# Dealing one weight's quantisation anew over the last eight attention steps of a fused attention and feed-forward kernel

## The chip, the cores and the metric

The kernel runs on one core of a Trainium2 chip. Its engines are TensorE (PE in the rows, with PEld for its weight loads), VectorE (DVE), ScalarE (ACT), GpSimd (POOL) and SyncE (SP), which only issues transfers. Each engine works through its own instructions in order, and they wait for each other through semaphores. The metric is the device time of one execution in microseconds (us), less being better.

## What is computed

One launch computes four residual blocks over eight sequences of 128 rows with 512 features. The first block's condition is a paged attention, and the feed-forward behind it multiplies two matrices that are first quantised in blocks of 32 to powers of two times fp8:

```python
def quantize_mx(x2d):
    xb = x2d.reshape(M, K // BLOCK, BLOCK)
    amax = jnp.max(jnp.abs(xb), axis=-1)
    exp = jnp.floor(jnp.log2(jnp.maximum(amax, 1e-38))) - EMAX_E4M3
    scale = jnp.exp2(jnp.clip(exp, -127.0, 127.0))
    q = jnp.clip(xb / scale[..., None], -E4M3_MAX, E4M3_MAX)
    return q.astype(jnp.float8_e4m3fn), scale
...
x = x + _L0_ffn_ref(_L0_cond_ref(x, ...), L0_ffn_weight, L0_ffn_bias)
```

The attention has 32 query heads over 8 key heads, 512 cached keys and 128 new ones; the change concerns only the quantisation of `L0_ffn_weight`, a matrix of 512 by 512, which needs no input of the attention. The three later blocks (expert and low-rank feed-forwards) are as before.

## The kernel before

**The steps.** The attention is 64 steps: eight key heads times eight sequences (`STEPS = NG * NB`). A step k works on three things at once: it scores the four query heads of (head, sequence) number k, turns and multiplies the probabilities of step k - 1 with the values, and adds the output projection of step k - 2 into `acc`. The order of instructions on every engine is written out by hand in a function `step` per engine.

On **TensorE** a step is, in this order: the first half of the query projection for the next step (L1878); the transpose of the new key (L1892), for which the low half of kT (L1509) must be there; the second half of the projection; scores of head 0 (L1636), first and second turn of the last step's probabilities (L1658) around scores of head 1; the key and value projection (L1616); the values' products 0 and 1 (L1671) with a turn between them, scores of head 2, a turn, values 2; the output projection (L1616) into the bank M; the fifth turn, values 3, scores of head 3, transposes of the cached keys (L1955), values 4, transposes of the queries (L1966). Values i wait for the low half of pT number i.

On **VectorE** a step is: normalisation of the last step's fourth head (`rcp`, L1108, and L1115), the low halves of qT (L1437), oT (L1440) and the new key's kT (L1443); *place 0*; the pass over the scores of head 0 (`top`, L1101, which adds the mask and takes the row minimum); pT half 0 (L1091), pass 1, pT half 1, the query's rotation (L1460 to L1465), pT half 2, pass 2, the new value and key, pT half 3, normalisation of head 0, the key's scaling (L1489); *place 1*; the addition of M into acc (L1499), pT half 4, pass 3; *place 2*; the low half of the cached kT (L1509). A pass follows its scores; scores of head h wait for pass h - 1 of the step to be done, an S bank being used by two heads in turn. ScalarE makes each high half, each exponential behind a pass, and normalises two heads. GpSimd makes the low half of vc near the start of a step (L620), issues the gathers of the cached keys (L553), and at some steps of each head makes the low halves of the next weights (wo in the head's second and third steps, L577 and L579).

**The quantisation.** The weight w0 is loaded into `raw`, in four chunks of 128 rows, over the space of a weight that is no longer needed. Over steps 56 to 63 VectorE does one chunk c every two steps, in pieces that `w0_piece(n, place)` calls: `w0_first` (the closing multiply of the chunk before, L1183, then the block exponents, L1134 to L1142, seven small instructions), `w0_scale` (L1146), `w0_exponent` (a mask of bits, L1199), `w0_round` (L1202 and L1203), `w0_back` (a subtraction, L1206), `w0_clamp` (L1209). Nearly all of them write one scratch row, qa or qb, and so follow each other through `link`, a wait for the own instruction just issued. The closing multiply writes w0q, which lies over wo's staging buffer, so the first one waits for GpSimd's last low half of wo:

```python
if c == 1:
    dve.wait_ge(z.wo_lo, REP * NG)
...
if n.k % 2 == 0:
    (w0_first, w0_scale, w0_exponent)[place](c)
else:
    (w0_round, w0_back, w0_clamp)[place](c)
```

The last closing multiply stands near the start of step 64, which has no scores of its own. TensorE turns the finished w0q in step 64 (L1820), behind a long product (`fold`, L1623).

Of the kernel before, what the change touches and what calls it, by code (L numbers as in the profile page):

```python
# [10 lines left out]
ALU = mybir.AluOpType  # L11
# [4 lines left out]
HID = 512  # L16
NB = 8
NG = 8
REP = 4
KC = HID // P  # L20
# [5 lines left out]
STEPS = NG * NB  # L26
# [236 lines left out]
def program(nc, io):  # L263

    with ExitStack() as ctx:
# [4 lines left out]
        def at(name, offset, shape, dt=F32):  # L270

            return nc.alloc_sbuf_tensor_at(name, shape, dt, offset=FIRST + int(offset * KB))
# [3 lines left out]
        def small(name, shape, dt=F32):  # L276
            place = small_at[0]
            size = int(np.prod(shape[1:])) * 4
            small_at[0] += (size + 31) // 32 * 32
            assert small_at[0] <= 19.5 * KB  # L280
            return nc.alloc_sbuf_tensor_at(name, shape, dt, offset=FIRST + place)
# [54 lines left out]
        raw = at("raw", 19.5, [P, KC, HID])  # L336
        qa = at("qa", 27.5, [P, HID])
        qb = at("qb", 29.5, [P, HID])
        w0q = at("w0q", 31.5, [P, KC, HID], BF16)
# [51 lines left out]
        e0 = small("e0", [P, 3, 16])  # L391
# [22 lines left out]
        z = AttentionSems(semaphore)  # L414
        f = FeedForwardSems(semaphore)
# [598 lines left out]
        def _(dve):  # L1014
            linked = [0]

            def link(ins):

                linked[0] += 1
                ins.then_inc(z.setup, 1)  # L1020
                dve.wait_ge(z.setup, linked[0])
# [103 lines left out]
            blocks = lambda ap: ap.rearrange("p (g i) -> p g i", i=32)  # L1125
            word = lambda ap: ap.bitcast(I32)

            def spread(ap, width):
                return ap.rearrange("p (g i) -> p g i", i=1).to_broadcast([P, width // 32, 32])

            def exponents(src, e, width):

                amax, inv, scale = e[:, 0, 0:width // 32], e[:, 1, 0:width // 32], e[:, 2, 0:width // 32]
                link(dve.tensor_reduce(amax, blocks(src), AX, ALU.max, apply_absolute_value=True))  # L1134

                link(dve.tensor_scalar(word(amax), word(amax), 23, None, ALU.logical_shift_right))
                link(dve.tensor_scalar(word(amax), word(amax), 9.0, None, ALU.max))

                dve.tensor_scalar(word(inv), word(amax), -1.0, 262.0, ALU.mult, ALU.add)
                link(dve.tensor_scalar(word(scale), word(amax), -8.0, None, ALU.add))  # L1140
                dve.tensor_scalar(word(inv), word(inv), 23, None, ALU.logical_shift_left)
                link(dve.tensor_scalar(word(scale), word(scale), 23, None, ALU.logical_shift_left))  # L1142

            def scaled(src, s1, e, width):

                link(dve.tensor_tensor(blocks(s1), blocks(src), spread(e[:, 1, 0:width // 32], width), ALU.mult))  # L1146
# [20 lines left out]
            def indices():  # L1167

                dve.wait_ge(f.ids_in, 64)
                link(dve.tensor_copy(identb[:, :], ident[:, :]))  # L1170
                link(dve.tensor_copy(f8[:, :], ids1[:, :]))
                dve.tensor_scalar(rows1[:, :], f8[:, :], float(P), tcols[:, 0:1], ALU.mult, ALU.add)
                link(dve.tensor_copy(f1[:, :], ids2[:, :]))
                dve.tensor_scalar(lora_rows[:, :], f1[:, :], float(R2), tcols[:, 1:2], ALU.mult, ALU.add).then_inc(f.idx_ready, 1)
                link(dve.tensor_copy(f8b[:, :], ids3[:, :]))
                link(dve.tensor_scalar(sel3[:, :], f8b[:, :], tcols[:, 2:3], None, ALU.is_equal))

            def w0_first(c):

                if c:  # L1180
                    if c == 1:
                        dve.wait_ge(z.wo_lo, REP * NG)
                    dve.tensor_tensor(blocks(w0q[:, c - 1, :]), blocks(qa[:, :]), spread(e0[:, 2, :], HID), ALU.mult).then_inc(f.w0_q, 1)  # L1183
                if c < KC:
                    if c == 0:
                        dve.wait_ge(f.w0_in, 16)
                    else:
                        dve.wait_ge(f.w0_q, c)
                    exponents(raw[:, c, :], e0, HID)

            def w0_scale(c):
                if c == 0:
                    dve.wait_ge(z.wkv_lo, 2 * NG)
                scaled(raw[:, c, :], qa[:, :], e0, HID)
                if c == KC - 1:
                    dve.sem_inc(f.w0_read, 1)

            def w0_exponent(c):
                link(dve.tensor_scalar(word(qb[:, :]), word(qa[:, :]), 0x7F800000, None, ALU.bitwise_and))  # L1199

            def w0_round(c):
                link(dve.tensor_scalar(qb[:, :], qb[:, :], 2.0 ** -6, 1.5 * 2.0 ** 20, ALU.max, ALU.mult))  # L1202
                link(dve.tensor_tensor(qa[:, :], qa[:, :], qb[:, :], ALU.add))  # L1203

            def w0_back(c):
                link(dve.tensor_tensor(qa[:, :], qa[:, :], qb[:, :], ALU.subtract))  # L1206

            def w0_clamp(c):
                link(dve.tensor_scalar(qa[:, :], qa[:, :], 448.0, -448.0, ALU.min, ALU.max))  # L1209

            def w0_piece(n, place):

                c = (n.k - (STEPS - 8)) // 2
                if 0 <= c < KC:
                    if n.k % 2 == 0:
                        (w0_first, w0_scale, w0_exponent)[place](c)
                    else:
                        (w0_round, w0_back, w0_clamp)[place](c)

            def wc_lo(k):  # L1220
                dve.wait_ge(f.high, high_part(f"wc{k}"))
# [205 lines left out]
            def step(n, before, prev, cur, nxt):  # L1427
# [2 lines left out]
                    norm(n0, 3)  # L1430
                if n.k == NB:
                    indices()
                if n.k == STEPS:
                    w0_first(KC)
                if cur:
                    wait(dve, z.qt_hi, n.count(1, 1))
                    dve.tensor_tensor(qT[:, 1, :], T[:, 0, :], qT[:, 0, :].bitcast(F32), ALU.subtract).then_inc(z.qt_lo, 1)  # L1437
# [3 lines left out]
                if cur:  # L1441
                    wait(dve, z.kn_hi, n.count(1, 1))
                    dve.tensor_tensor(kT[:, 1, CACHED:KEYS], T[:, 1, 0:P], kT[:, 0, CACHED:KEYS].bitcast(F32),  # L1443
                                      ALU.subtract).then_inc(z.kn_lo, 1)
                    w0_piece(n, 0)
                    top(n, 0)
# [39 lines left out]
                if nxt:  # L1486
                    wait(dve, z.k_mult, n.count(2, 4))
                    wait(dve, z.rms_ready, n.count(1, 2))
                    dve.tensor_scalar(k1[:, :], k1[:, :], rms[:, d, REP:REP + 1], None, ALU.mult).then_inc(z.k_roped, 1)  # L1489
                w0_piece(n, 1)  # L1490
                if n.k == STEPS:
                    wc_lo(0)
# [11 lines left out]
                if cur:  # L1504
                    top(n, 3)
                w0_piece(n, 2)
                if nxt:
                    wait(dve, z.kc_hi, n.count(1, 2))
                    dve.tensor_tensor(kT[:, 1, 0:CACHED], T[:, 1, :], kT[:, 0, 0:CACHED].bitcast(F32),  # L1509
                                      ALU.subtract).then_inc(z.kc_lo, 1)  # L1510
                if n.it is None and n.k <= 0:
                    opening(n)

            run(dve, step)

            wa_lo()
# [17 lines left out]
            for s in range(1, NB):  # L1534
                a, b, c, d = s, s - 1, s - 2, s - 3
# [590 lines left out]
```

## Time and profile before

| | us |
|---|---|
| median of 3 runs | 1444.14 |
| lowest and highest | 1443.32, 1444.25 |
| the profiled execution | 1444.15 |
| its span, first to last instruction | 1442.4 |
| TensorE busy in the span | 1385.3 (96%) |
| VectorE busy | 1159.3 (80%) |
| ScalarE busy | 943.3 (65%) |
| GpSimd busy | 642.8 (45%) |

The profile tells when each instruction of one execution ran, and what ended the idle time in front of it. Its times count from the first instruction, so 1.75 us of the execution lie outside of the span. Busy shares are averages over the whole program; the eight steps in question run from about 995 to 1146 us. The ends of matmuls are modelled, so that a pass of TensorE is best read by the starts of its instructions.

### The profile page before, as it was taken

The numbers are of one execution on the slowest core, as the hardware profiler recorded it, in microseconds if no ns is written. First come the engines' busy times: TensorE is split into PE (matmuls) and PEld (weight loads), VectorE is DVE, ScalarE is ACT, GpSimd is POOL, SyncE is SP. The second block draws the span as 40 slices with busy tenths as digits, with TensorE's granted clock in tenths as the row PEclk, the third lists the DMA queues.
The fourth block names the chain that finished last, engine by engine and source line by source line (L and its number), as shares of the span: only waits on it lengthen the run. The fifth ranks groups of instructions, "written<-read, shape, count | busy, mean of one in ns | idle before, by whom it ended". The sixth has DMA issues, their size and how long they took to land.

```text
span 1442.4 us, 24184 instructions
## 1 busy us (share of the span) xinstructions
PE 1385.3 (96%) x8122; PEld 1192.3 (83%) x8130; DVE 1159.3 (80%) x2776; ACT 943.3 (65%) x2344; POOL 642.8 (45%) x725
## 2 busy tenths in 40 slices
PE   4899999999999999999999999999899899999998
PEld 4688888888888888888888888888788665788876
DVE  7888888888888788888888888888899758788853
ACT  5777777878787777777777787777666534232221
POOL 5544553645464536454654465445532123224201
PEclk9999999999999999999999999999999999999998
DMA  4311211111121112111201121101111352011100
GB/s 148 134 39 30 74 60 30 44 60 60 36 72 39 59 30 74 30 60 30 74 30 63 35 77 59 34 30 59 30 30 33 142 200 88 30 59 45 45 8 22
DMA packets 25500, 83.09 MB, mean 58 GB/s; under 512 B 7184, under 2 KB 8080, under 8 KB 21152
## 3 DMA queue, kind: packets, MB, share of 16 engines
q0 software_dynamic: 13600, 42.48, 9.3%
q1 hardware_dynamic: 11152, 38.90, 7.7%
q8 instruction: 66, 1.08, 0.3%
q14 instruction: 58, 0.48, 0.1%
q10 hardware_dynamic: 624, 0.15, 0.0%
HBM read 79.41 MB, written 2.10 MB: 57 GB/s over the span
## 4 chain that ended last, share of the span: by engine, by line
PE 77%; DVE 13%; ACT 4%; issue 4%; POOL 2%; DMA 0%; DVEq 0%; SPq 0%; POOLq 0%; ACTq 0%
PE M L1616 16%; PE O L1671 13%; PE S L1636 13%; PE M L1878 10%; PE T L1658 8%; PE S L1616 7%; PE T L1966 2%; DVE pT L1091 2%; PE T L1955 1%; PE T L1616 1%; DVE prob L1101 1%; POOL kv_raw L553 1%; ACT pT L706 1%; PE S L1623 1%; PE O L1616 1%
## 5 line engine op out<-in xcount | busy, mean ns | idle before, releaser
L553 POOL DMA_INDIRECT kv_raw<-in_kv,rows x256 | 268.1, 1047 | 125.9 <-issue 63.6
L1101 DVE CUSTOM_DVE_ANT_0 prob<-S,mask,rms 128x640 f32<-128x640 f32 x256 | 225.5, 881 | 107.5 <-PE S L1636 104.9
L1636 PE MATMUL S<-kT,qT 128*128 128x320 f32 x1536 | 274.3, 314 | 1.9 <-DVE qT L1437 1.7
L1636 PEld LDWEIGHTS S<-kT,qT 128*128 128x128 f32 x1536 | 242.3, 189 | 20.5 <-DVE qT L1437 2.8
L620 POOL TENSOR_TENSOR vc<-kv_raw,vc 128x512 fp32r<-128x512 f32 x64 | 83.0, 1297 | 379.3 <-ACT vc L878 379.3
L1671 PE MATMUL O<-pT,vc 128*128 128x512 f32 x768 | 243.0, 424 | 7.3 <-DVE pT L1091 7.0
L706 ACT ACTIVATE pT<-T 128x512 fp32r<-128x512 f32 x320 | 187.1, 585 | 94.9 <-PE T L1658 94.7
L1091 DVE TENSOR_TENSOR pT<-T,pT 128x512 fp32r<-128x512 f32 x320 | 219.3, 686 | 24.8 <-ACT pT L706 23.8
L731 ACT ACTIVATE prob<-prob,nbias 128x640 f32<-128x640 f32 x256 | 211.5, 826 | 26.3 <-DVE nbias L1101 19.3
L1878 PE MATMUL M<-wq,xT 128*128 128x512 f32 x768 | 203.8, 412 | 17.7 <-DVE wq L1032 12.7
L1658 PE MATMUL T<-ident,prob 128*128 128x128 f32 x1280 | 192.9, 273 | 2.1 <-DVE prob L1115 2.1
L1616 PE MATMUL M<-wo,oT 128*128 128x512 f32 x768 | 186.4, 391 | 0.0
L1658 PEld LDWEIGHTS T<-ident,prob 128*128 128x128 f32 x1280 | 160.0, 141 | 21.2 <-DVE prob L1115 2.6
L1878 PEld LDWEIGHTS M<-wq,xT 128*128 128x128 f32 x768 | 137.3, 192 | 46.6 <-DVE xT L1026 17.9
L1616 PEld LDWEIGHTS M<-wo,oT 128*128 128x128 f32 x768 | 144.1, 188 | 32.5
L1671 PEld LDWEIGHTS O<-pT,vc 128*128 128x128 f32 x768 | 125.6, 190 | 24.0 <-DVE pT L1091 13.0
L737 ACT ACTIVATE prob<-prob,rsum 128x640 f32<-128x640 f32 x128 | 105.5, 824 | 42.6 <-DVE rsum L1108 42.6
L1616 PE MATMUL M<-wkv,xT 128*128 128x256 f32 x768 | 108.2, 290 | 3.5 <-ACT qs L886 3.4
L594 POOL TENSOR_TENSOR w<-raw,w 128x512 fp32r<-128x512 f32 x32 | 42.3, 1352 | 135.5 <-ACT w L741 135.5
L1616 PEld LDWEIGHTS M<-wkv,xT 128*128 128x128 f32 x768 | 96.6, 192 | 4.2 <-ACT qs L886 3.9
L944 ACT ACTIVATE kT<-T 128x512 fp32r<-128x512 f32 x64 | 38.2, 597 | 69.4 <-PE T L1955 69.4
L646 POOL TENSOR_TENSOR rms<-msq,neg_half 128x5 f32<-128x5 f32 x64 | 80.0, 1251 | 5.0
(294 smaller groups left out, 2341.4 us busy)
## 6 DMA issues: line engine op xcount, KB each, us to landing
wq_raw<-in_wq SPq DMA_DIRECT2D x8, 1024.0 KB, 4.9
wo_raw<-in_wo SPq DMA_DIRECT2D x8, 1024.0 KB, 4.9
wkv_raw<-in_wkv SPq DMA_DIRECT2D x8, 512.0 KB, 4.4
kv_raw<-in_kv,rows POOLq DMA_INDIRECT x256, 3.0
w_raw<-in_w SPq DMA_DIRECT2D x2, 1024.0 KB, 5.9
res<-in_x SPq DMA_DIRECT2D x8, 256.0 KB, 3.0
we_raw<-in_we SPq DMA_DIRECT2D x2, 1024.0 KB, 5.9
out_x<-osb SPq DMA_DIRECT2D x8, 256.0 KB, 3.0
```

Of the source, the lines that this page charges most:

```text
L553: pool.indirect_dma_start(kv_raw[:, n.par, t, :], None, io["kv"], bass.IndirectOffsetOnAxis(ap=rows[:, n.c, t:t + 1], axis=0))\
L620: pool.tensor_tensor(vc[:, n.par, 1, :, :], kv_raw[:, n.par, :, P:2 * P], vc[:, n.par, 0, :, :].bitcast(F32), ALU.subtract).then_inc(z.v_l ...
L706: act.activation(pT[:, tile_buffer(n, i), 0, :], T[:, i % 2, :], ACT.Copy).then_inc(z.pt_hi, 1)
L731: act.activation(prob[:, n.par, h, :], prob[:, n.par, h, :], ACT.Exp, bias=nbias[:, n.par, h:h + 1], scale=-1.0, accum_out=lsum[:, n.par, ...
L737: act.activation(prob[:, n.par, h, :], prob[:, n.par, h, :], ACT.Copy, scale=rsum[:, n.par, h:h + 1]).then_inc(z.norm_act, 1)
L1091: dve.tensor_tensor(pT[:, tile_buffer(n, i), 1, :], T[:, i % 2, :], pT[:, tile_buffer(n, i), 0, :].bitcast(F32), ALU.subtract).then_inc(z. ...
L1101: dve.tensor_tensor_reduce(prob[:, n.par, h, :].rearrange("p (a k) -> p a k", a=2), S[:, h % 2, :, 0:HALF], mask[:, n.c, :].rearrange("p ( ...
L1616: ins = pe.matmul(out, stationary(a, k), moving(b, k), start=(first and i == 0), stop=(last and i == total - 1))
L1636: ins = pe.matmul(S[:, h % 2, half, 0:HALF], qT[:, a, h * P:(h + 1) * P], kT[:, b, half * HALF:(half + 1) * HALF], start=(a == 0 and b == ...
L1658: ins = pe.transpose(T[:, i % 2, h * P:(h + 1) * P], prob[:, n.par, h, t * P:(t + 1) * P], ident[:, :])
L1671: ins = pe.matmul(O[:, :], v[:, a, :], pT[:, tile_buffer(n, i), b, :], start=(i == 0 and a == 0 and b == 0), stop=(i == NT - 1 and a == 1))
L1878: ins = pe.matmul(M[:, :], xT[:, a, k, b1 * P:(b1 + 1) * P], wq[:, b, k, :], start=(k == 0 and i == 0), stop=(k == KC - 1 and i == 2))
```

## The change

The pieces of the quantisation are dealt to other places of the same eight steps, and two of them to other steps. `w0_first` is split in two: `w0_last(c)`, the closing multiply with the wait for wo, and `w0_first(c)`, the exponents alone. In the even steps (56, 58, 60, 62) place 0 is empty; place 1 holds the closing multiply of the chunk before and the exponents; place 2 the scaling. In the odd steps (57, 59, 61, 63) place 0 holds the mask, place 1 both rounding instructions, place 2 the subtraction and the clamp, and in step 63 the last closing multiply too, which leaves step 64. The arithmetic, its order and the buffers stay the same.

```diff
+            def w0_last(c):
+                if c == 0:
+                    dve.wait_ge(z.wo_lo, REP * NG)
+                dve.tensor_tensor(blocks(w0q[:, c, :]), blocks(qa[:, :]), spread(e0[:, 2, :], HID), ALU.mult).then_inc(f.w0_q, 1)
+
             def w0_first(c):
-
-                if c:
-                    if c == 1:
-                        dve.wait_ge(z.wo_lo, REP * NG)
-                    dve.tensor_tensor(blocks(w0q[:, c - 1, :]), blocks(qa[:, :]), spread(e0[:, 2, :], HID), ALU.mult).then_inc(f.w0_q, 1)
-                if c < KC:
-                    if c == 0:
-                        dve.wait_ge(f.w0_in, 16)
-                    else:
-                        dve.wait_ge(f.w0_q, c)
-                    exponents(raw[:, c, :], e0, HID)
+                if c == 0:
+                    dve.wait_ge(f.w0_in, 16)
+                else:
+                    dve.wait_ge(f.w0_q, c)
+                exponents(raw[:, c, :], e0, HID)
...
                 c = (n.k - (STEPS - 8)) // 2
-                if 0 <= c < KC:
-                    if n.k % 2 == 0:
-                        (w0_first, w0_scale, w0_exponent)[place](c)
-                    else:
-                        (w0_round, w0_back, w0_clamp)[place](c)
+                if not 0 <= c < KC:
+                    return
+                if n.k % 2 == 0 and place == 1:
+                    if c:
+                        w0_last(c - 1)
+                    w0_first(c)
+                if n.k % 2 == 0 and place == 2:
+                    w0_scale(c)
+                if n.k % 2 and place == 0:
+                    w0_exponent(c)
+                if n.k % 2 and place == 1:
+                    w0_round(c)
+                if n.k % 2 and place == 2:
+                    w0_back(c)
+                    w0_clamp(c)
+                    if c == KC - 1:
+                        w0_last(c)
...
-                if n.k == STEPS:
-                    w0_first(KC)
```

## Rows read from the trace of the kernel before

**Rows 1.** Windows, score to score: step 53, then 56, 57, 58, 60, 62.

```profile
core 0: us, PE busy (x) PEld busy (x) DVE busy (x) ACT busy (x) POOL busy (x), PEclk, DMA share, GB/s
943.32:960.46 17.14, 17.14 (x105) 15.24 (x104) 14.01 (x34) 12.68 (x33) 7.11 (x9) 1.00 0.10 32
995.36:1013.13 17.77, 17.39 (x105) 15.29 (x104) 16.44 (x44) 12.67 (x33) 7.03 (x9) 1.00 0.10 30
1013.13:1031.08 17.95, 17.57 (x105) 15.29 (x104) 16.71 (x38) 14.10 (x36) 10.29 (x13) 1.00 0.11 31
1031.08:1055.02 23.94, 20.02 (x105) 17.52 (x104) 17.48 (x46) 13.43 (x35) 9.50 (x13) 0.86 0.07 22
...
1072.98:1092.42 19.44, 17.94 (x106) 15.35 (x104) 18.04 (x45) 12.66 (x33) 7.17 (x9) 1.00 0.09 28
...
1110.40:1128.82 18.42, 15.50 (x94) 13.10 (x92) 17.03 (x43) 12.34 (x33) 2.34 (x3) 1.00 0.45 172
```

**Rows 2.** Waits of TensorE from 990 to 1110 us: total, times, longest.

```profile
PE O L1671 <- DVE pT L1091: 6.9, 8, 3.9
```

**Rows 3.** Timeline of VectorE, ordinary step 53: start, duration, line [idle before, releaser].

```profile
944.59 0.88 DVE L1101 CUSTOM_DVE_ANT_0 prob<-S,mask,rms 128x640 f32<-128x640 f32 x1 [1.34 <-PE S L1636]
...
953.47 0.28 DVE L1489 TENSOR_SCALAR k<-k,rms 128x128 f32<-128x128 f32 x1
954.20 0.69 DVE L1499 TENSOR_TENSOR acc<-M,acc 128x512 f32<-128x512 f32 x1 [0.45 <-PE M L1616]
955.26 0.69 DVE L1091 TENSOR_TENSOR pT<-T,pT 128x512 fp32r<-128x512 f32 x1 [0.38 <-ACT pT L706]
956.36 0.88 DVE L1101 CUSTOM_DVE_ANT_0 prob<-S,mask,rms 128x640 f32<-128x640 f32 x1 [0.41 <-PE S L1636]
...
957.28 0.69 DVE L1509 TENSOR_TENSOR kT<-T,kT 128x512 fp32r<-128x512 f32 x1
```

**Rows 4.** Timeline of TensorE, ordinary step 53: the last values, the key's transpose.

```profile
956.36 0.94 PE L1671 MATMUL O<-pT,vc 128*128 128x512 f32 x3
...
958.97 0.27 PE L1892 MATMUL T<-ident,k 128*128 128x128 f32 x1
```

**Rows 5.** Timeline of VectorE: place 2 of step 56, place 0 of steps 57 and 58.

```profile
1009.84 0.42 DVE L1199 TENSOR_SCALAR qb<-qa 128x512 int32<-128x512 int32 x1
...
1012.98 1.41 DVE L1202 TENSOR_SCALAR qb<-qb 128x512 f32<-128x512 f32 x1
1014.42 0.69 DVE L1203 TENSOR_TENSOR qa<-qa,qb 128x512 f32<-128x512 f32 x1
1015.33 0.88 DVE L1101 CUSTOM_DVE_ANT_0 prob<-S,mask,rms 128x640 f32<-128x640 f32 x1 [0.21 <-DVE qa L1203]
...
1034.88 0.69 DVE L1183 TENSOR_TENSOR w0q<-qa,e 128x512 bf16<-128x512 f32 x1 [3.61 <-POOL wo L579]
...
1037.67 0.88 DVE L1101 CUSTOM_DVE_ANT_0 prob<-S,mask,rms 128x640 f32<-128x640 f32 x1 [0.21 <-DVE e L1142]
```

**Rows 6.** Windows of TensorE: time, busy, granted clock (PEclk), DMA share, GB/s.

```profile
1038.09:1044.92 6.83, 5.70 (x19) 0.50 0.21 64
...
1130.25:1133.67 3.42, 3.42 (x16) 0.50 0.87 219
```

**Rows 7.** Timeline of GpSimd, step 57: vc's low half, first of four wo products.

```profile
1012.81 1.29 POOL L620 TENSOR_TENSOR vc<-kv_raw,vc 128x512 fp32r<-128x512 f32 x1 [8.19 <-ACT vc L878]
...
1026.46 0.74 POOL L577 TENSOR_TENSOR wo<-wo_raw,wo 128x256 fp32r<-128x256 f32 x1 [3.88 <-ACT wo L726]
```

**Rows 8.** Timeline of VectorE: fourth pass of step 62; reciprocal starting step 64.

```profile
1125.53 0.88 DVE L1101 CUSTOM_DVE_ANT_0 prob<-S,mask,rms 128x640 f32<-128x640 f32 x1 [0.41 <-PE S L1636]
...
1144.87 0.16 DVE L1108 RECIPROCAL rsum<-lsum 128x1 f32<-128x1 f32 x1 [0.72 <-ACT prob L731]
```

**Rows 9.** Timeline of TensorE: key's transpose, scores of step 63; first turn of step 64.

```profile
1127.63 0.30 PE L1892 MATMUL T<-ident,k 128*128 128x128 f32 x1 [0.73 <-DVE kT L1509]
1128.82 1.50 PE L1636 MATMUL S<-kT,qT 128*128 128x320 f32 x6 [0.88 <-DVE qT L1437]
...
1145.68 1.09 PE L1658 MATMUL T<-ident,prob 128*128 128x128 f32 x8 [2.15 <-DVE prob L1115]
```

## The prediction

> **What bounds the kernel now.** I looked first at the windows of the steps, cut at the first score matmul of each [rows 1]. An ordinary step, the first row, takes 17.14 us and PE is busy for all of it, so TensorE sets the pace and VectorE is idle for 3.13 us (17.14 - 14.01). From step 56 on, where the quantisation is dealt in, no step keeps 17.14: step 56 takes 17.77, step 57 17.95 (59 and 61 repeat it within 0.03), step 58 23.94, step 60 19.44, step 62 18.42. From the start of step 56 to that of step 62 the rows give 1110.40 - 995.36 = 115.04 us, against 6 x 17.14 = 102.84: **12.2 us of lateness**. The waits of TensorE say who makes it late [rows 2]: eight waits, 6.9 us in all, for VectorE's low half of the turned probabilities (pT), so the values' matmuls stand behind VectorE.
>
> The timeline of VectorE says where. In an ordinary step [rows 3] it waits 1.34 us for the scores ahead of its first pass over them (prob): place 0, just ahead of that pass, has that much to spare. In the quantising steps [rows 5] place 0 holds more: in step 57 it runs from 1012.98 to the pass at 1015.33, 2.35 us; in step 58 it begins with a wait of 3.61 us for GpSimd's low half of wo, and then takes 2.79 us (1034.88 to 1037.67). The part beyond the spare time delays the pass, then the pT halves behind it, then the values. Check: 2.35 less the lateness of step 57, 0.81, leaves 1.5 free, near the 1.34 seen idle. In step 58 the long idle also costs clock: from 1038.09 to 1044.92 the granted clock is 0.50 [rows 6], which is 1.2 of 2.4 GHz, after PE had stood still for 3.9 us, the longest of its waits [rows 2].
>
> **The change, part by part.** All arithmetic stays on VectorE; no DMA moves. What moves is which place a piece lies in.
>
> *Place 0, even steps (56, 58, 60, 62):* the closing multiply and the exponents leave. Place 0 becomes empty, and so does the wait for wo there: GpSimd's last wo product ends just ahead of 1034.88, and place 1 comes some 10.4 us after a step's start (953.7 - 943.32 [rows 1, 3]; about 1041.5 in step 58), so the wait is over before it is asked. Nothing of these steps' lateness at the first pass stays; in the first six steps that clears all 12.2 us except what the odd steps keep and what the later places add, next.
>
> *Place 1, even steps:* multiply and exponents land between the roped key's scaling (L1489) and the addition into acc (L1499). That is not free. Behind it on VectorE are queued acc, the last pT half, and the fourth pass; TensorE's last values wait for that pT half. An ordinary step shows the room [rows 3, 4]: 0.45 us idle ahead of acc, 0.38 us ahead of the last pT half, and that half ends at 955.95 (955.26 + 0.69) where the last values start at 956.36, so 0.41 more: **1.24 us free**. The group costs 2.79 in step 58, with 0.2 of it the pause ahead of the pass, so I take 2.7; step 56 has no multiply, so 2.0 (2.7 less the 0.7 of L1183). So TensorE stalls 0.75 us at the last values in step 56 and 1.45 in 58 and in 60. Bounds: 0 if the last pT half turns out to have more room than one step shows, 1.7 if the whole 2.79 counts and a handover is lost.
>
> *Place 2, even steps:* the scaling (0.7) takes the place of the exponent mask (0.42), ahead of the kT half (L1509). That half ends at 957.97 and the key's transpose starts at 958.97 [rows 3, 4]: 1.0 us of cover, so nothing is paid. Without cover it would be 0.3.
>
> *Place 0, odd steps (57, 59, 61, 63):* one mask in place of two instructions. Its price here has not been seen. Below: 0.42 us, what it takes at place 2. Above: 1.41, what L1202, of the same shape, takes at this very place [rows 5], where GpSimd's vc product runs from 1012.81 for 1.29 us [rows 7]. I take the upper end, for the place is the same: the pass then starts about 0.72 us earlier than before (L1203 with its handover, 1014.42 to 1015.1, goes), and 0.81 of lateness becomes 0.1; with the lower end it becomes 0. The Trainium skill, SBUF — State Buffer, section Who interferes with whom, says that a VectorE instruction in a two-port mode, or with two inputs in SBUF, waits out a GpSimd instruction that reads SBUF. By that rule the mask waits as L1202 does, and the lateness left would be the same 0.1.
>
> *Place 1, odd steps:* L1202 uncontended (0.46) and L1203 (0.7), 1.2 us against 1.24 free: 0, at most 0.1. GpSimd is quiet at that place.
>
> *Place 2, odd steps:* the subtraction (0.73) joins the clamp (0.46): 1.2 us ahead of the kT half, 1.0 of cover: **0.2 us** each. In step 57 GpSimd's four wo products begin at 1026.46 and run back to back, 0.74 each, for about 3 us [rows 7], beside place 2 (some 1027.8). Either instruction may be held by one of them: 0 to 1.5, and I take 0.7 there.
>
> *The end.* Before, step 63 starts its scores late because the kT half (0.73) and the qT half (0.88) come late [rows 9]. In step 62 the fourth pass will come 14.5 us after the start (ordinarily 956.36 - 943.32 = 13.04, plus 1.45), and scores follow 3.3 us behind it as before (1128.82 - 1125.53 [rows 8, 9]), plus 0.3 for the longer place 2: 18.1 for 18.42, 0.3 saved. In step 63 place 2 grows to subtraction, clamp and closing multiply, 1.9 us from 1143.73 (1144.87 less 0.72 of idle and 0.42 of clamp); the reciprocal behind it starts at 1144.87 now, the 0.72 spent on a wait for ScalarE [rows 8], and would start at 1145.65: **0.8 lost**, because the last turn of the probabilities waits for it [rows 9]. The multiply that leaves step 64 gives nothing back: TensorE's long fold follows that turn and covers it. Between 62 and 63 the clock now falls for 3.42 us [rows 6], after 1.6 us of idle; TensorE will idle there for 1.45 + 0.7 + 0.9 or more, so the fall lasts as long (0 added) or as long as that of step 58 (another 3.4 us at half, 1.7 added). I take 0.85.
>
> **Sum.** Lateness left in steps 56 to 61: 0.75 + (0.1 + 0.2 + 0.7) + 1.45 + 0.3 + 1.45 + 0.3 = 5.25, for 12.2: 6.95 saved. The end: + 0.3 - 0.8 - 0.85 = -1.35. Together **5.6 us faster**. The profiled execution took 1444.15 us, a hair from the median of 1444.14, so both give **1438.5 us**.
>
> **The rivals.**
> *A. The later places are hidden.* If the last pT half is not what TensorE waits for, the stalls of 0.75, 1.45, 1.45 and 1.45 (step 62) do not come: 5.1 less, 1433.4. For it: no even step of before shows a stall there. Against it: none of them had more than 0.75 us in place 1, and the spare time is counted from rows.
> *B. The clock falls in the even steps.* A stall of TensorE at the last values, 0.75 to 1.7 us, is followed by a stretch at half clock, as in step 58. From rows: 6.83 us at half costs 3.4. After each of steps 56, 58 and 60 that is 10.2, and with 0.85 more after 62, 1449.5: **slower**. It decides once two of the three fall so. For it: 1.6 us of idle brought the clock down between 62 and 63. Against it: PE idles 1.5 in step 60 of before (19.44 - 17.94), in pieces, and its row keeps clock 1.00. The Trainium skill, TensorE: Matmul & The Clock Gate, section on HAM oscillation, describes such a loop, in which each burst behind a gap starts at the low clock; by it the time would be that of this rival.
> *C. Port and queue.* VectorE's moved pieces are held by GpSimd more than I take: the mask and both pieces of place 2 at 0.7 to 1.0 more in steps 57, 59 and 61: some 2.5 us, 1441.
> *D. Nothing much.* VectorE was busy 18.04 and 16.7 us in an even and an odd step; if its sum and not its order sets the pace, only the wait of 3.61 leaves, and a new wait of like length at place 1 would take that too: 1444. Against it: its ordinary 14.01 with 3.5 of even pieces is 17.5, well under 19.44.
>
> **How the numbers follow.** Forecast 0.58, A 0.10, B 0.05, C 0.17, D 0.10. No change means within 0.2%, 2.9 us, about what a measurement of this kernel can tell: 1441.3 to 1447.0. Forecast, A and 0.12 of C lie below it: 0.80 faster; the rest of C, and D: 0.15 the same; B: 0.05 slower. The range leaves out the far half of A, B and most of D: 1434.5 to 1442.0.
>
> **What would show it.** Right: step 58 falls from 23.94 to about 18.6 with clock 1.00 and no wait for wo; steps 57, 59 and 61 come to 17.4 or so; in steps 58 and 60 TensorE's longest wait is at the fifth value product, for pT, 1.45 us; L1199 takes about 1.4 in odd steps; the reciprocal ahead of the last turn starts later behind L1183. Wrong: even steps at 17.2 (A), half clock inside steps 56 to 61 (B), L1206 or L1209 above 0.9 beyond step 57 (C), VectorE without idle time in every step (D).

## The result, and the profile after

The changed kernel takes **1438.72 us** (median of 8 runs, 1437.46 to 1440.37), the kernel before 1444.2 in the same comparison (8 runs, 1443.05 to 1446.29): a ratio of 0.9962, interval 0.9953 to 0.997. That is 5.5 us faster, and 1438.5 was forecast. The profiled execution of the changed kernel took 1439.96 us with a span of 1438.2.

First the windows of the changed kernel, cut as before at the first scores of each step, for all of steps 56 to 63; the last one ends at the first turn of step 64.

```profile
core 0: us, PE busy (x) PEld busy (x) DVE busy (x) ACT busy (x) POOL busy (x), PEclk, DMA share, GB/s
995.50:1013.00 17.50, 17.39 (x105) 15.29 (x104) 15.77 (x43) 12.70 (x33) 7.10 (x9) 1.00 0.10 31
1013.00:1030.97 17.97, 17.50 (x105) 15.19 (x104) 17.05 (x39) 14.10 (x36) 10.84 (x13) 1.00 0.11 31
1030.97:1052.15 21.18, 19.07 (x105) 16.41 (x104) 17.38 (x46) 13.32 (x35) 10.00 (x13) 0.92 0.08 25
1052.15:1069.51 17.36, 17.29 (x106) 15.16 (x104) 15.47 (x37) 12.70 (x33) 7.06 (x9) 1.00 0.10 32
1069.51:1087.83 18.32, 17.48 (x105) 15.25 (x104) 16.85 (x46) 12.68 (x33) 7.18 (x9) 1.00 0.09 30
1087.83:1105.39 17.56, 17.51 (x105) 15.20 (x104) 16.64 (x39) 12.67 (x33) 7.34 (x9) 1.00 0.10 31
1105.39:1123.11 17.72, 15.10 (x93) 13.04 (x91) 16.11 (x44) 12.68 (x33) 2.35 (x3) 0.99 0.47 179
1123.11:1140.12 17.01, 14.20 (x72) 11.95 (x72) 13.56 (x29) 8.48 (x16) 4.20 (x4) 0.90 0.46 150
```

Set against the forecast, step by step (us; the first two columns from [rows 1, 9] and the prediction's terms):

| step | before | forecast | after |
|---|---|---|---|
| 56 | 17.77 | 17.9 | 17.50 |
| 57 | 17.95 | 18.1 | 17.97 |
| 58 | 23.94 | 18.6 | **21.18** |
| 59, 61 | 17.96, 17.98 | 17.4 each | 17.36, 17.56 |
| 60 | 19.44 | 18.6 | 18.32 |
| 62 | 18.42 | 18.1 | 17.72 |
| 63 | 16.86 | 18.5 | 17.01 |

The eight steps fall from 150.3 us to 144.6, by 5.7, where the forecast's terms make 5.6. But two of them are well off it: step 58 is 2.6 longer than forecast, and step 63 is 1.5 shorter. The rest of the execution, outside these steps, is 1.5 longer in this profile, 1.4 of it behind the last turn of the probabilities, which stands at the start of step 64.

The waits of TensorE in steps 56 to 61 (stretch 990 to 1105 us; total, times, longest) have shrunk from eight for pT of 6.9 us [rows 2] to these:

```profile
PE O L1680 <- DVE pT L1091: 2.9, 2, 2.1
PE T L1901 <- DVE kT L1518: 0.5, 1, 0.5
```

The long one is in step 58, at the last values, and it costs clock as well: behind it TensorE is granted half clock for 3.40 us, and two more stretches of that length follow, one around the start of step 63 and one around the last turn (time, busy, granted clock, DMA share, GB/s; 0.50 is 1.2 of 2.4 GHz):

```profile
1047.60:1051.00 3.40, 3.40 (x12) 0.50 0.00 0
1122.70:1126.10 3.40, 2.99 (x12) 0.50 0.63 124
1139.70:1143.10 3.40, 2.98 (x10) 0.50 0.02 5
```

What step 58 waits for stands in VectorE's timeline of its place 1 (L1181 is the closing multiply, L1134 the first of the exponents' instructions, L1508 the addition into acc):

```profile
1042.48 0.29 DVE L1498 TENSOR_SCALAR k<-k,rms 128x128 f32<-128x128 f32 x1 [1.18 <-POOL rms L646]
1042.68 0.69 DVE L1181 TENSOR_TENSOR w0q<-qa,e 128x512 bf16<-128x512 f32 x1
1043.40 0.69 DVE L1134 TENSOR_REDUCE e<-raw 128x16 f32<-128x512 f32 x1
...
1045.11 0.69 DVE L1508 TENSOR_TENSOR acc<-M,acc 128x512 f32<-128x512 f32 x1
1045.72 0.68 DVE L1091 TENSOR_TENSOR pT<-T,pT 128x512 fp32r<-128x512 f32 x1
```

The multiply itself no longer waits for GpSimd's wo, as forecast. But the instruction just ahead of it, the key's scaling, waits 1.18 us for GpSimd's root mean square (rms), and the whole group stands behind that. GpSimd's timeline shows why rms is late: it follows vc's low half, four wo products and four gathers on GpSimd's own queue, from 1030.66 to its end at 1042.37 (1041.03 + 1.34).

```profile
1030.66 1.29 POOL L620 TENSOR_TENSOR vc<-kv_raw,vc 128x512 fp32r<-128x512 f32 x1 [1.49 <-ACT vc L878]
...
1033.99 0.73 POOL L579 TENSOR_TENSOR wo<-wo_raw,wo 128x256 fp32r<-128x256 f32 x1
...
1039.77 0.95 POOL L553 DMA_INDIRECT kv_raw<-in_kv,rows  x1 [0.30 <-issue]
...
1041.03 1.34 POOL L646 TENSOR_TENSOR rms<-msq,neg_half 128x5 f32<-128x5 f32 x1
```

TensorE's last values of steps 58 and 60 then show the two stalls, with rms late and with rms in time:

```profile
1046.45 0.96 PE L1680 MATMUL O<-pT,vc 128*128 128x512 f32 x3 [2.10 <-DVE pT L1091]
...
1083.71 0.96 PE L1680 MATMUL O<-pT,vc 128*128 128x512 f32 x3 [0.84 <-DVE pT L1091]
```

The same wait was to be had in the kernel before, in a step without quantisation at this point of the head (step 50, VectorE):

```profile
903.32 0.29 DVE L1489 TENSOR_SCALAR k<-k,rms 128x128 f32<-128x128 f32 x1 [1.18 <-POOL rms L646]
```

### The profile page after: what moved, and what is told of

It reads as the page before. It is cut to its first block, busy times and chain, and to the rows that moved or that the text cites. A ratio compares the mean times of both kernels' runs of the same rounds, so it can differ in the third digit from the quotient of the medians.

```text
span 1438.2 us, 24191 instructions
## 1 busy us (share of the span) xinstructions
PE 1385.8 (96%) x8130; PEld 1193.7 (83%) x8130; DVE 1155.2 (80%) x2776; ACT 943.8 (66%) x2344; POOL 643.7 (45%) x725
## 4 chain that ended last, share of the span: by engine, by line
PE 80%; DVE 11%; ACT 3%; issue 3%; POOL 3%; DMA 0%; DVEq 0%; SPq 0%; POOLq 0%; ACTq 0%
PE M L1625 16%; PE O L1680 13%; PE S L1645 13%; PE M L1887 12%; PE T L1667 8%; PE S L1625 7%; PE T L1975 2%; POOL kv_raw L553 2%; PE T L1964 1%; DVE pT L1091 1%; DVE prob L1101 1%; PE T L1625 1%; PE S L1632 1%; ACT pT L706 1%; PE O L1625 1%
## 5 line engine op out<-in xcount | busy, mean ns | idle before, releaser
L1887 PE MATMUL M<-wq,xT 128*128 128x512 f32 x768 | 206.7, 416 | 17.7 <-DVE wq L1032 12.7
L1887 PEld LDWEIGHTS M<-wq,xT 128*128 128x128 f32 x768 | 139.3, 195 | 46.7 <-DVE xT L1026 17.9
```

The costliest lines, as they stand in the source:

```text
L1887: ins = pe.matmul(M[:, :], xT[:, a, k, b1 * P:(b1 + 1) * P], wq[:, b, k, :], start=(k == 0 and i == 0), stop=(k == KC - 1 and i == 2))
```

## The experiments

The theory was that VectorE's place 1 has about 1.24 us of room and that what exceeds it is paid by TensorE; in step 58 the wait for rms uses up that room first. The main rivals were that the wait of 3.61 us for wo was the whole gain, and that order doesn't matter because VectorE's sum sets the pace. Each kernel below is timed beside the kernel before; each ratio carries its interval.

**Step 58 alone.** The kernel before, with only step 58 dealt anew.

```
-                    if n.k % 2 == 0:
+                    if n.k == STEPS - 6 and place < 2:
+                        if place == 1:
+                            w0_first(c)
+                            w0_scale(c)
+                    elif n.k % 2 == 0:
```

> The kernel before, with only step 58 dealt anew: its closing multiply (with the wait for wo), exponents and scaling all lie at place 1; every other step as before. Theory one (places decide, and the wait for wo is only one part of the gain): place 1 then holds some 3.1 us, the key's scaling ahead of it waits 1.2 us for GpSimd as it does in step 58 of the changed kernel, so TensorE idles about 3.0 us at the last values instead of 3.9 at the first, the clock falls again, and step 58 takes about 21.8 us instead of 23.94: 1442. Rival (the wait for wo was the whole gain, the other moves are a wash): about 1438.7, as the changed kernel.

Measured: 1441.87 us, ratio 0.9985 (0.9976 to 0.9994). That is 2.3 us of the 5.5, so the wait for wo was not the whole gain. What that wait alone was worth isn't told apart here, because the wait for rms comes in its place. Windows of step 58 and its last values:

```profile
1031.33:1051.55 20.22, 17.39 (x106) 15.28 (x105) 17.43 (x46) 13.34 (x35) 9.74 (x13) 1.00 0.09 27
...
1047.43 0.96 PE L1675 MATMUL O<-pT,vc 128*128 128x512 f32 x3 [2.83 <-DVE pT L1091]
```

The stall came, 0.73 longer than in the changed kernel because the scaling lies there too (it takes 0.7); the clock stayed at 1.00 this time, so step 58 took 20.22 and not the 21.8 expected with a fall.

**Place 1 ahead of the key's scaling.** The changed kernel, with the group put ahead of the instruction that waits for rms.

```
+                w0_piece(n, 1)
                 if nxt:
                     wait(dve, z.k_mult, n.count(2, 4))
                     wait(dve, z.rms_ready, n.count(1, 2))
                     dve.tensor_scalar(k1[:, :], k1[:, :], rms[:, d, REP:REP + 1], None, ALU.mult).then_inc(z.k_roped, 1)
-                w0_piece(n, 1)
```

> The changed kernel with place 1 moved ahead of the key's scaling, so that the pieces run while VectorE would wait for GpSimd's rms. Theory one (step 58 of the changed kernel stalls 2.1 us because its key's scaling waits 1.18 us for rms, which GpSimd brings late behind four wo products, and that stall costs clock too): the stall at the last values falls to about 1.0, the clock stays at 1.00, step 58 falls from 21.2 to about 18.3 us, other steps keep within 0.1: 1435.8. Rival (the stall is the length of the pieces alone, whatever stands ahead): the same pieces still lie ahead of acc, step 58 keeps 21 us: 1438.7.

Measured: 1439.08 us, ratio 0.9962 (0.9949 to 0.9976): the 1435.8 expected was missed. The windows of steps 58 and 63 and the last values of 58:

```profile
1031.24:1049.57 18.33, 17.48 (x105) 15.28 (x104) 16.85 (x46) 13.32 (x35) 9.84 (x13) 1.00 0.10 29
...
1120.66:1138.68 18.02, 15.22 (x72) 13.18 (x72) 13.69 (x29) 8.48 (x16) 4.20 (x4) 0.83 0.43 142
...
1045.46 0.96 PE L1680 MATMUL O<-pT,vc 128*128 128x512 f32 x3 [0.85 <-DVE pT L1091]
```

Inside step 58 the reading is borne out: the stall falls from 2.10 to 0.85, that of step 60, and the step from 21.18 to 18.33. The wait for rms was what made step 58 longer than step 60. But step 63 is 1.0 longer here, at a granted clock of 0.83 for 0.90.

**The last multiply back in step 64.** The changed kernel, with the fourth chunk's closing multiply behind the norm again.

```
-                    if c == KC - 1:
-                        w0_last(c)
...
+                if n.k == STEPS:
+                    w0_last(KC - 1)
```

> The changed kernel with the last closing multiply back in step 64, behind the normalisation. Theory one (the multiply at the end of step 63 delays the reciprocal and the last turn): the turn comes 0.7 us earlier, and the fall of the clock that now follows it may go (another 1.4): 1436.6 to 1438.0. Rival (TensorE's long fold covers this end either way): 1438.7.

Measured: 1438.82 us, ratio 0.9961 (0.9947 to 0.9974), unchanged. The wait ahead of the last turn fell from 2.79 to 2.18 us, but step 63 took 17.41, at a clock of 0.83. Its step 58, the same code as in the changed kernel, kept its clock:

```profile
1031.50:1051.12 19.62, 17.51 (x106) 15.27 (x104) 16.95 (x46) 13.34 (x35) 9.84 (x13) 1.00 0.09 28
...
1122.18:1139.59 17.41, 15.23 (x71) 13.14 (x71) 13.10 (x28) 8.49 (x16) 4.21 (x4) 0.83 0.43 147
...
1139.59 1.09 PE L1667 MATMUL T<-ident,prob 128*128 128x128 f32 x8 [2.18 <-DVE prob L1115]
```

So of step 58's 21.18 some 1.56 (21.18 - 19.62) were the clock's, which doesn't fall there in each execution, and 1.29 (19.62 - 18.33) the wait for rms.

**Both of these edits.**

> Place 1 ahead of the key's scaling and the last closing multiply back in step 64, together. Theory one (both save TensorE's waiting time, and the last two runs hid it behind falls of the clock that come at different spots from execution to execution): steps 58 and 63 keep the shorter waits (0.85 at the last values of step 58, 2.1 to 2.2 ahead of the last turn), 1436.5 to 1438, about 1 us below the changed kernel. Rival (the shorter waits are given back in the clock each time): 1438.7 to 1439.

Measured: 1436.65 us, ratio 0.9953 (0.9939 to 0.9966), as expected. Its profile keeps both shorter waits, 0.87 at the last values of step 58 and 2.18 ahead of the last turn. The step from the changed kernel's 0.9962 is within the intervals, so the times alone don't show a gain over it.

**The floor.** The quantisation is left out; four plain copies of the raw chunks, one in each of steps 60 to 63, take its place.

```
+                if n.k >= STEPS - 4 and place == 1:
+                    c = n.k - (STEPS - 4)
...
+                    dve.tensor_copy(w0q[:, c, :], raw[:, c, :]).then_inc(f.w0_q, 1)
```

> Leaves out the quantisation of the weight: no exponents, scaling, rounding or clamp; four plain copies of the raw chunks at place 1 of steps 60 to 63 stand for it, so the output is that of an unquantised weight. Theory one (all lateness of steps 56 to 63 is VectorE's quantising, place by place): steps 56 to 61 return to 17.14 us, steps 62 and 63 take about 33 together: 8 to 9 us below the changed kernel, 1430. Rival (part of the lateness is GpSimd's and ScalarE's work for the last head, which stays): steps 57 and 58 stay near 18, 1433 or more.

Measured: 1430.72 us, ratio 0.9907 (0.9892 to 0.9922), as expected. Steps 56 to 61 all take the ordinary 17.14; here steps 56, 58 and 63:

```profile
995.91:1013.05 17.14, 17.14 (x106) 15.24 (x104) 14.01 (x34) 12.69 (x33) 7.11 (x9) 1.00 0.10 32
1030.19:1047.33 17.14, 17.14 (x105) 15.24 (x104) 13.94 (x34) 13.33 (x35) 9.76 (x13) 1.00 0.09 31
...
1115.08:1130.52 15.44, 13.11 (x72) 10.64 (x72) 10.39 (x24) 8.70 (x17) 4.21 (x4) 1.00 0.42 134
```

So the quantisation cost about 13.5 us before (1444.2 - 1430.7) and 8 after the change.

**The exponents back at place 0, the multiply alone at place 1.** The changed kernel, with a second buffer of exponents (e1) so that the next chunk's need not wait for the last multiply.

```
+                if n.k % 2 == 0 and place == 0:
+                    w0_first(c)
                 if n.k % 2 == 0 and place == 1:
                     if c:
                         w0_last(c - 1)
-                    w0_first(c)
...
+                exponents(raw[:, c, :], [e0, e1][c % 2], HID)
```

> The changed kernel with a second buffer for exponents, so that the exponents of a chunk can lie at place 0 of the even steps again, as before the change, and the closing multiply of the chunk before stays at place 1 alone. Theory one (each place has its own room, 1.4 to 1.5 us at place 0 and about 1.35 at place 1, and only the excess is paid): exponents at place 0 take 2.1 to 2.2 us and cost 0.65 in each even step, place 1 costs nothing; steps 56, 58, 60 take about 17.8, 18.3 and 17.8 for 17.5, 19.6 to 21.2 and 18.3 of the changed kernel: 1436.7 to 1437.5. Rival (place 0 is the costly place as such, and emptying it was what helped): steps 58, 60 and 62 go back towards 19.4: 1441 or more.

Measured: 1440.09 us, ratio 0.9973 (0.9964 to 0.9982), between the two. Step 60 fell to 17.95, for about 17.8 expected; step 58 took 20.04, for 18.3, because place 0 there meets GpSimd's products. VectorE's exponents in step 58 and the pass that stands behind them, and last the pass of step 60:

```profile
1031.37 0.68 DVE L1135 TENSOR_REDUCE e<-raw 128x16 f32<-128x512 f32 x1
1032.08 0.70 DVE L1137 TENSOR_SCALAR e<-e 128x16 int32<-128x16 int32 x1
...
1034.09 0.78 DVE L1141 TENSOR_SCALAR e<-e 128x16 int32<-128x16 int32 x1
1034.90 0.17 DVE L1142 TENSOR_SCALAR e<-e 128x16 int32<-128x16 int32 x1
...
1035.36 0.88 DVE L1102 CUSTOM_DVE_ANT_0 prob<-S,mask,rms 128x640 f32<-128x640 f32 x1 [0.21 <-DVE e L1143]
...
1070.81 0.89 DVE L1102 CUSTOM_DVE_ANT_0 prob<-S,mask,rms 128x640 f32<-128x640 f32 x1 [0.21 <-DVE e L1143]
```

Four instructions over 16 numbers a partition take 0.66 to 0.78 us each while GpSimd's vc and wo products run back to back (1030.76 to 1034.8 in this trace); the next one, 0.03 us behind the fourth, takes 0.17. The pass comes 4.28 us into the step (1035.36 - 1031.08), for 1.27 in an ordinary one [rows 1, 3], so it is 3.0 us late. In step 60, where all six small instructions of the exponents take 0.17 or 0.18 each, it comes 2.18 into the step (1070.81 - 1068.63): some 2.1 of the 3.0 are the waits for GpSimd.

**Exponents once for all chunks, pieces dealt finer.** From the last two results: the maxima of the four chunks one by one in steps 55 and 56, the other exponent instructions once over all 64 values at the end of 56; place 1 ahead of the key's scaling; up to step 62 at most two large pieces at place 1 and one at the others. The fourth chunk starts in step 63 at a fourth place, by the rotation (3 below), and ends in step 64 (4 below).

```
+                (first - 1, 1): [(w0_max, 0)], (first - 1, 2): [(w0_max, 1)],
+                (first, 0): [(w0_max, 2)], (first, 1): [(w0_max, 3)], (first, 2): [(w0_all, None)],
+                (first + 1, 1): [(S_, 0), (M_, 0)], (first + 1, 2): [(X_, 0)],
+                (first + 2, 1): [(A_, 0), (B_, 0)], (first + 2, 2): [(C_, 0)],
+                (first + 3, 1): [(W_, 0), (S_, 1)], (first + 3, 2): [(M_, 1)],
+                (first + 4, 0): [(X_, 1)], (first + 4, 1): [(A_, 1), (B_, 1)], (first + 4, 2): [(C_, 1)],
...
+                (first + 7, 3): [(W_, 2), (S_, 3), (M_, 3)], (first + 7, 1): [(X_, 3), (A_, 3)], (first + 7, 2): [(B_, 3)],
+                (STEPS, 4): [(C_, 3), (W_, 3)],
```

(first is step 56; S, M, X, A, B, C, W are scaling, mask, bound, addition, subtraction, clamp and closing multiply.)

> A new dealing: the maxima of the four chunks are taken one by one in steps 55 and 56 and all exponents made at once at the end of step 56 (six small instructions in place of twenty-four), place 1 lies ahead of the key's scaling and never holds more than two large instructions (1.2 to 1.45 us), place 2 one, place 0 at most one; chunk four runs in step 63 where the query's rotation would be, and ends in step 64. Theory one (room of 1.4 to 1.5, 1.35 and 1.0 us at the three places; only excess is paid): steps 56 to 61 take 17.15 to 17.4, no idle of TensorE over 0.3 in them, no fall of the clock there, the end near that of the kernel without quantisation: 1432 to 1433.5. Rival (VectorE's work as such costs TensorE, in whatever place it lies): steps 57 to 61 stay at 17.5 to 18.3 on average and the time near 1437.

Measured: **1431.65 us**, ratio 0.9916 (0.9902 to 0.9929): slightly below what was expected, faster than the kernel before and the changed one, and 0.9 us above the floor's median. Windows of steps 56, 58, 60 and 63:

```profile
994.81:1012.13 17.32, 17.32 (x105) 15.18 (x104) 15.76 (x42) 12.73 (x33) 7.06 (x9) 1.00 0.10 31
...
1029.34:1046.59 17.25, 17.25 (x106) 15.28 (x104) 15.60 (x38) 13.34 (x35) 9.74 (x13) 1.00 0.10 32
...
1063.84:1081.12 17.28, 17.28 (x106) 15.28 (x105) 16.60 (x38) 12.67 (x33) 7.35 (x9) 1.00 0.11 32
...
1114.79:1130.96 16.17, 13.35 (x72) 10.66 (x72) 13.21 (x29) 8.69 (x17) 4.41 (x4) 0.99 0.50 158
```

In each of the first three TensorE is busy for the whole step. VectorE still does 1.6 to 2.6 us more than its ordinary 14.01 in each of them, and nearly all of it lies in each place's room: the steps are 0.1 to 0.2 us longer than the ordinary 17.14.

**The same exponents, the pieces at the changed kernel's places.** Tells the batch from the finer dealing; place 1 and the last multiply are those of the kernel with both edits.

```
+            for c in range(KC):
+                even, odd = first + 2 * c, first + 2 * c + 1
+                if c:
+                    deal[even, 1] = [(W_, c - 1)]
+                deal[even, 2] = [(S_, c)]
+                deal[odd, 0] = [(M_, c)]
+                deal[odd, 1] = [(X_, c), (A_, c)]
+                deal[odd, 2] = [(B_, c), (C_, c)]
```

> The maxima and all exponents of the four chunks made once in steps 55 and 56, as in the last dealing (eighteen small instructions fewer), but everything else at the changed kernel's places: multiply alone at place 1 of the even steps, scaling at their place 2, mask, rounding, subtraction with clamp in the odd steps; place 1 ahead of the key's scaling, last multiply in step 64. It tells the saved work from the dealing. Theory one (only what exceeds a place's room is paid, and at the even steps' place 1 that was the exponents): even steps 58 and 60 come to about 17.2, odd steps stay at 17.5 (17.9 in step 57), 1433 to 1434; the finer dealing is worth 1.5 to 2 us of the 5 and the saved excess at place 1 the rest. Rival (the finer dealing made the gain, the batch next to none): 1436 or more.

Measured: 1434.68 us, ratio 0.9934 (0.992 to 0.9948), 0.7 above the range expected and well below the rival's 1436. Steps 58 and 60 (below) are near the ordinary length; the odd ones keep 0.4 to 0.8 of lateness, both as expected.

```profile
1031.98:1049.21 17.23, 17.23 (x106) 15.24 (x104) 15.23 (x38) 13.33 (x35) 9.85 (x13) 1.00 0.10 31
1066.71:1083.91 17.20, 17.20 (x106) 15.23 (x104) 15.22 (x38) 12.68 (x33) 7.21 (x9) 1.00 0.10 32
```

By the medians 2.0 us come from the batch (1436.65 to 1434.68) and 3.0 from the finer dealing, about twice the 1.5 to 2 expected of the latter; the ratios, 0.9953, 0.9934 and 0.9916, put both at some 2.7 us, and their intervals of about 2 us each way don't tell the two shares apart. In the profiles the split is the other way: from the start of step 56 to the last turn the three kernels take 142.2, 137.5 and 136.1 us, 4.7 for the batch and 1.4 for the finer dealing, and 1.7 of the 4.7 lie in step 63, where the clock is 0.84 in the first profile and 1.00 in the second. Which share is the larger stays open.

**The changed kernel again, beside place 1 ahead of the key's scaling again.** Both timed side by side, because the second experiment missed its time.

> The changed kernel once more, on the chip of the next one. Theory one: 1438 to 1439.5.

> Place 1 ahead of the key's scaling, once more, beside the changed kernel on the same chip. Theory one (step 58 saves 1.3 us of waiting in every execution; falls of the clock at the end of step 62 blur it): 0.8 to 1.5 us below the changed kernel. Rival (the clock gives it back): equal.

Measured: 1439.05 us (1437.96 to 1440.16) and 1438.72 us (1438.04 to 1439.77), ratios 0.9965 (0.9952 to 0.9977) both: the same time, so the rival holds. The windows of steps 58 and 63, first of the changed kernel, then of the other:

```profile
1031.54:1051.14 19.60, 17.50 (x105) 15.28 (x104) 16.93 (x46) 13.34 (x35) 9.85 (x13) 1.00 0.09 27
1122.27:1140.28 18.01, 15.23 (x71) 13.11 (x71) 13.79 (x29) 8.54 (x17) 4.21 (x4) 0.84 0.47 142
```

```profile
1030.32:1048.65 18.33, 17.49 (x106) 15.25 (x105) 16.85 (x46) 13.32 (x35) 9.83 (x13) 1.00 0.09 29
1119.70:1137.06 17.36, 14.30 (x71) 11.97 (x71) 13.69 (x29) 8.49 (x16) 4.21 (x4) 0.90 0.44 148
```

Step 58 again gains 1.27 us, and the clock of step 58 is 1.00 in both. In these two profiles the stretch from the last turn to the end is 296.3 us for the one and 299.1 for the other. The one has half clock there for 3.4 us behind the turn and then not before the last 9 us; the other has it for 3.4 us at the turn, and again for 6.8 us near 1222 and 3.4 near 1394. So step 58's gain is real, and it doesn't show in the whole time. That later falls of the clock eat it is what these two profiles show; that they do so on the average of all runs is an inference.

## Why the prediction came out right

The total was right, and so were most steps of the working; that the total came so close is because the errors of the steps that missed cancelled.

- **Place 0, even steps: right.** The pass is no longer delayed by the multiply and the exponents, and no wait for wo is left: in step 58 the multiply starts at 1042.68, right behind the key's scaling. Rival D is refuted: VectorE's instructions stayed the same, only their order changed, and the time fell by 5.5 us; and *the floor* shows that the lateness of steps 56 to 61 is all the quantisation's. By the medians, dealing *step 58 alone*, with its wait for wo, brings less than half of the gain.
- **Place 1, the room: right; the price: too high.** In step 56 the exponents take 1.70 us (1005.84 to 1007.54, first one to acc), and in step 60 the group takes 2.43 (1079.94 to 1082.37), for 2.0 and 2.7. Less the lateness that came of them, 0.36 and 1.18 for 0.75 and 1.45, the room is 1.34 and 1.25, for 1.24. Rival A is refuted by the same rows: the stall is there, 0.84 in step 60.
- **Place 1 in step 58: the step that failed.** "TensorE stalls ... 1.45 in 58" was mis-sized: it stalled 2.10 and the clock then fell, and step 58 took 21.18, or 19.6 where the clock held, for 18.6. The room was counted in step 53, where rms comes in time. At step 58's point of the head GpSimd has vc, the wo products and the gathers ahead of rms, and VectorE waits 1.18 us for it, which eats the room that the group was to have: the group takes 2.43 us (1042.68 to 1045.11), and the last values start 15.48 us into the step (1046.45), 2.44 later than in step 53 [rows 1, 4], so no room was left. "The wait is over before it is asked" was true of wo and passed over rms, one instruction ahead on the same queue. *Place 1 ahead of the key's scaling* shows it: without that wait step 58 takes 18.33, like step 60.
- **The clock in even steps (rival B): in part.** It fell after one stall, of 2.10 us, in one of the three profiles of kernels with this step 58 (the changed kernel twice, and the one with the last multiply back), and cost 1.6 there. The stall of 0.84 in step 60 brought none, nor did one of 2.83 in *step 58 alone*. Steps 59 to 61 of the changed kernel have clock 1.00. The Trainium skill, TensorE: Matmul & The Clock Gate, section on HAM oscillation, describes a loop in which the clock falls anew at each gap; this trace shows no such train of falls.
- **Odd steps: right in length, the mask's price only in part.** The mask, held at place 0 as taken, took 1.34 us for 1.41 in steps 57 and 61; in step 59 it took 0.42, the lower bound, for it began at 1051.33 and GpSimd's vc product only at 1051.68, and in step 63 0.95. Steps 59 and 61 came to 17.36 and 17.56 for 17.4. Rival C came true in step 57 only, where it had been counted: the clamp took 0.85 us beside the wo products, for 0.43 in step 59, and the step 17.97 for 18.1. VectorE's mask and clamp of step 57, and the mask of step 59:

```profile
1012.93 1.34 DVE L1198 TENSOR_SCALAR qb<-qa 128x512 int32<-128x512 int32 x1
...
1027.73 0.85 DVE L1208 TENSOR_SCALAR qa<-qa 128x512 f32<-128x512 f32 x1
...
1051.33 0.42 DVE L1198 TENSOR_SCALAR qb<-qa 128x512 int32<-128x512 int32 x1
```

- **The end: mis-sized, and to the other side.** For steps 62 and 63 a loss of 1.35 was forecast; they gained 0.55 (35.28 to 34.73). Step 62 took 17.72 for 18.1, by the same cheaper group as step 60. The reciprocal comes 16.21 us into step 63 (1139.32), for 16.05 before, so 0.16 was lost of the 0.8 forecast. The prediction left out that place 0 of step 63 is relieved too: its fourth pass comes 13.61 us into the step (1136.72), for 14.10 before (1142.92), which covers 0.49 of the longer place 2. The wait ahead of the last turn did grow, to 2.79 from 2.15. The half clock around the start of step 63 lasted 3.40 us as before, so none of the 0.85 came here; in the second profile of the changed kernel it did, with step 63 at 18.01.

The errors, + 2.6 in step 58, - 0.8 in steps 56, 57 and 60, + 0.1 in 59 and 61, and - 1.9 in steps 62 and 63, all but cancel. The falls of the clock alone move the terms of steps 58 and 63 by 1.0 to 1.6 us from one execution to another, so agreement of the totals within 0.2 us is luck.

## What to carry to other kernels

Count the room for filler work in the very step it goes to, or in a step at the same point of its cycle: the place that had 1.24 us in step 53 had all but none in step 58, because another engine's result came late there. Fill each place only up to its room, ahead of instructions that wait for others, and do the many small instructions once for all data: together that brought 7 us more than the change under study, nearly to the floor that leaving the work out gives. Run that floor early, for it says how much there is to win; and trust a gain of 1 us in one stretch only when the whole time shows it.

## What the runs showed of the hardware

Tiny VectorE instructions wait for GpSimd as large ones do: over 16 int32 numbers a partition, 0.66 to 0.78 us beside GpSimd's products and 0.17 without, one held by each of the four wo products. The reduction among them was not held: it took 0.68 beside vc's product, and 0.68 in step 56 of the changed kernel too. The Trainium skill, SBUF — State Buffer, section Who interferes with whom, states both, that forms such as tensor_scalar can take the shared ports and wait, and that a reduction on this chip doesn't; the trace agrees.

The granted clock falls at places that differ between executions of one kernel: in step 58 in one profile of the changed kernel and not in the other, for 3.4 us around the start of step 63 in one and 6.8 in the other. The mean clock of single runs of the changed kernel lies between 0.986 and 0.991, and their times between 1437.46 and 1440.37, so differences of 1 us can't be told by single runs.
